# Fourteen edge tiles of a two-layer graph network get their second table row from an adding gather instead of a VectorE add

## The chip, the cores and the metric

The kernel runs on one core of a Trainium2 chip. The metric is device time in microseconds of one execution. One profiled execution gives all durations below; three timed executions of the kernel before have a median of 698.67 us (698.03 to 701.55).

## What is computed

The reference normalizes 512 nodes of 1024 features, runs a graph attention layer over 8192 edges (sorted by destination), adds its result to the input, normalizes again and runs a weighted graph convolution. Only the attention layer's edge part matters here:

```python
feat = jnp.concatenate([n_f[edge_src], n_f[edge_dst]], axis=1)
e_hh = jax.nn.relu(feat[:E_HH] @ W_hh + b_hh)
e_oo = jax.nn.relu(feat[E_HH:E_HH + E_OO] @ W_oo + b_oo)
e_ho = jax.nn.relu(feat[E_HH + E_OO:] @ W_ho + b_ho)
logit = (jnp.concatenate([e_hh, e_oo, e_ho]) @ W_a + b_a)[:, 0]
m = jax.ops.segment_max(logit, edge_dst, num_segments=N)
```

Since a gather commutes with a matrix product, `feat @ W` is the sum of a row of `n_f @ W[:D]` (by source) and a row of `n_f @ W[D:] + b` (by destination).

## The kernel before

The 8192 edges are 64 tiles of 128. Tiles 0 to 51 use the tables of `W_ho`, tiles 52 to 61 those of `W_oo`, and the last two (HH) are multiplied directly. TensorE first makes the four tables (two weight kinds, two sides, 512 x 1024 each); they are stored to DRAM as internal tensors `table[kind][side]`.

Weights come in chunks c of 128 x 1024 fp32, numbered over the whole kernel. Each chunk is loaded by SyncE (`load`, L299, which waits until the `lo` of chunk c-4 is done, as there are four raw slots), rounded to fp32r by ScalarE (`hi`, L433), its remainder made by VectorE (`lo`, L595), and used by TensorE in three products for each output bank (`chunk`, L931 to L947). A `hi` or `lo` of chunk c also waits until TensorE is through chunk c-4. Chunks 0 to 31 make the tables; chunks 32 to 39 (six banks) and 40 to 47 (two banks) make the upper halves of the node update, "the top stage"; chunks 48 to 63 (four banks) are the HH edges, "the HH stage".

The edge tiles are spread over these chunks. For each tile i GpSimd runs `fetch(i)` (L379 to L387): it waits until tile i-5 is used up (a ring of `ROWS = 5` slots), then issues two indirect gathers of 128 rows of 4 KB, source rows into `rows[:, slot, 0]` and destination rows into `rows[:, slot, 1]`. VectorE runs `edge(i)` (L647 to L653): it waits for both gathers (`row_in[slot]`), adds the two halves (L651), waits for the add, and makes relu times `W_a` with a running sum (L652), which yields the logits. The order of VectorE is written out by hand: the loop at L714 runs `lo(c)`, then as many `edge` as `EDGES_BY[c]` allows, then what else is due after that chunk: `evacuate`, `keep_top` (moves finished banks out, L701), `low_of_edges` (L708), `lift_chunk` (prepares eight tiles' logits, L660 to L664, which go out to DRAM and come back broadcast to all partitions as `lift`), and `chunk_max` (masked maxima of one such group, four instructions at L673).

In the stretch that the change touches, the order is: tile 34 to 39 after `lo` of chunks 40 to 45 (one each), `keep_top` of six banks after tile 37, a `chunk_max` after tile 39, and a `lift_chunk` after `lo(46)`; tile 40 after `lo(49)`; tile 41 after `lo(51)`, with `keep_top` of the last two banks right behind it, for which TensorE's chunk 48 waits; tiles 42 to 47 after `lo` of chunks 53, 55, 57, 59, 61 and 63; a `chunk_max` after `lo(56)`; a `lift_chunk` after tile 47. Then VectorE evacuates the HH result (L748, L751), loads its registers (L772), and goes on with a `chunk_max` that needs the lift of tiles 40 to 47 back from DRAM.

GpSimd's queue in this stretch holds nothing but the gathers. SyncE holds the weight loads, ScalarE sends and fetches the lift rows (L270, L279).

Of the kernel before, what the change touches and what calls it, by code (L numbers as in the profile page):

```python
# [46 lines left out]
def build(nc, x, src, dst, edge_w, W_hh, b_hh, W_oo, b_oo, W_ho, b_ho, W_a, b_a, W_hn, b_hn, W_on, b_on,  # L47
# [10 lines left out]
    kind_of = lambda i: 0 if i < T - TILE_OO else 1  # L58
# [24 lines left out]
    with ExitStack() as ctx:  # L83
# [15 lines left out]
        def sem(name):  # L99
# [27 lines left out]
        ROWS, REPS = 5, 6  # L127
        rows, at = sb("rows", [P, ROWS, 2, D], F32)
# [19 lines left out]
        ids_i, _ = sb("ids_i", [P, 2, T], I32)  # L148
# [36 lines left out]
        table = [[nc.dram_tensor(f"table{k}{s}", [N, D], F32, kind="Internal").ap() for s in range(2)]  # L185
                 for k in range(3)]
# [10 lines left out]
        row_in = [sem(f"row_in{s}") for s in range(ROWS)]  # L197
# [43 lines left out]
                eng.wait_ge(bank_done, before + j + 1)  # L241

        MIX = 48
        EDGES_BY = [0] * C_BOT
        for c in range(20, C_BOT):
            if c < 28:
# [5 lines left out]
            else:  # L252
                n = min(40 + (c - C_HH + 1) // 2, MIX)
            EDGES_BY[c] = n
# [101 lines left out]
        @block.gpsimd  # L356
        def _(pool):
            pool.memset(ident[:, :], 0.0).then_inc(consts2, 1)
            pool.iota(node_no[:, :], [[1, N]], base=0, channel_multiplier=0,
                      allow_small_or_imprecise_dtypes=True).then_inc(consts, 1)  # L360
            pool.iota(node_id[:, :], [[P, B]], base=0, channel_multiplier=1,
                      allow_small_or_imprecise_dtypes=True).then_inc(consts, 1)
            pool.memset(ones_f[:, :], 1.0).then_inc(consts, 1)
            pool.memset(zeros[:, :], 0.0).then_inc(consts, 1)
            pool.memset(nhalf[:, :], -0.5).then_inc(consts, 1)
            pool.wait_ge(consts2, 1)
            pool.affine_select(out=ident[:, :], in_=ident[:, :], compare_op=ALU.not_equal, fill=1.0, base=0,
                               pattern=[[-1, P]], channel_multiplier=1).then_inc(consts, 1)
            pool.wait_ge(consts, 6)

            def power(n, dst_t, src_t, ready, done):
                pool.wait_ge(ready, n)
                pool.tensor_tensor(dst_t[:, :], src_t[:, :], nhalf[:, :], ALU.pow).then_inc(done, 1)  # L373

            power(1, rstd, veps, var_ready, rstd_ready)
            pool.wait_ge(ids_ready, 1)


            def fetch(i):  # L379

                kind, slot = kind_of(i), i % ROWS
                if i >= ROWS:
                    pool.wait_ge(edge_done, i - ROWS + 1)
                for side in range(2):
                    pool.indirect_dma_start(out=rows[:, slot, side, :], out_offset=None, in_=table[kind][side],  # L385
                                            in_offset=bass.IndirectOffsetOnAxis(ap=ids_i[:, side, i:i + 1], axis=0)
                                            ).then_inc(row_in[slot], 16)  # L387

            def tables_stored(kind):
                for s in range(STAGE):  # L390
                    pool.wait_ge(stored[s], 16 * 2 * (kind + 1))

            pool.wait_ge(h_out, 16)
            for side in range(2):
                for r in range(TILE_HH):
                    i = TE + r
                    pool.indirect_dma_start(out=h_edge[:, side, r, :], out_offset=None, in_=h_row,
                                            in_offset=bass.IndirectOffsetOnAxis(ap=ids_i[:, side, i:i + 1], axis=0)
                                            ).then_inc(hh_in[side][r], 16)
            tables_stored(0)  # L400
            for i in range(TE):
                if i and kind_of(i) != kind_of(i - 1):
                    tables_stored(kind_of(i))
                fetch(i)
            power(1, f_dst, wsum, wsum_ready, fac_ready)
            power(1, f_src, w_out, wdeg_ready, fac_ready)
            for pair in range(T // 2):

                pool.wait_ge(adj_done, T // 2 + pair - (RING - 1))
                t = 2 * pair  # L410
                pool.tensor_scalar(pick_src[pair % RING][:, 0, :], node_no[:, :], ids_f[:, 0, t:t + 1], None,  # L411
                                   ALU.is_equal).then_inc(even_ready, 1)
            for n in range(B):
                power(2 + n, rstd, veps, var_ready, rstd_ready)
# [148 lines left out]
        def _(dve):  # L563
            step = Step(dve, own)
# [82 lines left out]
            def edge(i):  # L647

                r = i % ROWS
                dve.wait_ge(row_in[r], (i // ROWS + 1) * 32)  # L650
                step(dve.tensor_tensor(rows[:, r, 0, :], rows[:, r, 0, :], rows[:, r, 1, :], ALU.add))  # L651
                dve.scalar_tensor_tensor(rows[:, r, 0, :], rows[:, r, 0, :], 0.0, wa_rep[:, :], ALU.max, ALU.mult,  # L652
                                         accum_out=logit[:, i:i + 1]).then_inc(edge_done, 1)  # L653

# [487 lines left out]
```

## Time and profile before

| | us |
|---|---|
| median of three timed executions | 698.67 |
| the profiled execution | 698.53 |
| its span, first to last instruction | 696.7 |
| VectorE busy | 518.7 |
| TensorE busy | 560.0 |
| GpSimd busy | 222.1 |

The profile names instructions by line, engine and operation. "w_lo L595" is `lo`, "w_hi L433" is `hi`, "rows L385" is a gather's issue on GpSimd (the time that GpSimd is busy with it, not the transfer), "rows L651" the add in question, "rows L652" the rest of the tile. Queue q0 carries all of GpSimd's gathers, q1 SyncE's loads and stores, q10 ScalarE's.

### The profile page before, as it was taken

How to read it: one execution, taken by the hardware profiler on the slowest of the kernel's cores; microseconds unless marked ns; L12 is line 12 of the kernel's file. 1: busy time of each engine (PE TensorE's matmuls, PEld its weight loads, DVE VectorE, ACT ScalarE, POOL GpSimd, SP SyncE). 2: the span in 40 equal slices, each digit the busy share in tenths (PEclk: the TensorE clock that was granted, in tenths of full speed). 3: DMA queues.
4: the chain of work that ended last, by engine and by line, in shares of the span. 5: the costliest groups of instructions: out<-in, count | busy, mean ns of one | idle time of the engine just before them, and what ended most of it. 6: DMA issues, size and time to landing. Idle time of an engine off the chain costs nothing.

```text
span 696.7 us, 9145 instructions
## 1 busy us (share of the span) xinstructions
PE 560.0 (80%) x2844; PEld 416.5 (60%) x2844; DVE 518.7 (74%) x824; ACT 287.2 (41%) x338; POOL 222.1 (32%) x178
## 2 busy tenths in 40 slices
PE   0999897997987069754996487868989699999996
PEld 0887786786876058533874243426444487877785
DVE  6754355499879969987796999988998537687224
ACT  3512347563201002312433699963788227314210
POOL 1300000377655713733233344004799000121000
PEclk9999899998998669957998699986999899999999
DMA  8982622899999999897758378003100064503002
GB/s 307 345 348 92 241 92 90 328 402 409 411 416 409 410 316 331 317 368 271 262 197 338 107 221 245 5 32 97 56 1 1 1 242 150 188 25 122 1 30 91
DMA packets 43658, 144.85 MB, mean 208 GB/s; under 512 B 5409, under 2 KB 5729, under 8 KB 43617
## 3 DMA queue, kind: packets, MB, share of 16 engines
q1 hardware_dynamic: 22496, 69.85, 27.9%
q0 software_dynamic: 18432, 67.12, 25.5%
q10 hardware_dynamic: 2688, 7.37, 3.1%
q8 instruction: 22, 0.36, 0.2%
q14 instruction: 20, 0.16, 0.1%
HBM read 131.70 MB, written 12.62 MB: 207 GB/s over the span
## 4 chain that ended last, share of the span: by engine, by line
PE 42%; DVE 31%; issue 11%; POOL 6%; DMA 5%; DVEq 3%; ACT 1%; SPq 1%; ACTq 0%; POOLq 0%
PE banks L942 23%; DVE rows L651 7%; PE banks L1033 6%; POOL rows L385 5%; DVE masked L673 4%; PE banks L1084 4%; DVE w_lo L595 4%; DMA rows<-table,ids_i 4%; PE banks L1101 4%; DVE pick_dst L764 4%; PE banks L989 3%; DVE rows L652 2%; DVEq L761 2%; DVE fT_lo L839 2%; PE banks L1045 1%
## 5 line engine op out<-in xcount | busy, mean ns | idle before, releaser
L385 POOL DMA_INDIRECT rows<-table,ids_i x124 | 148.6, 1199 | 249.7 <-DVE rows L652 123.9
L942 PE MATMUL banks<-w_hi,fT_hi 128*128 128x512 f32 x392 | 160.8, 410 | 56.5 <-DVE stage L685 28.1
L433 ACT ACTIVATE w_hi<-w_raw 128x1024 fp32r<-128x1024 f32 x88 | 92.2, 1060 | 271.6 <-PE banks L942 150.2
L595 DVE TENSOR_TENSOR w_lo<-w_raw,w_hi 128x1024 fp32r<-128x1024 f32 x88 | 106.5, 1223 | 95.9 <-ACT w_hi L433 95.4
L942 PE MATMUL banks<-w_lo,fT_hi 128*128 128x512 f32 x392 | 158.7, 405 | 0.0
L942 PE MATMUL banks<-w_hi,fT_lo 128*128 128x512 f32 x392 | 158.1, 403 | 0.0
L942 PEld LDWEIGHTS banks<-w_hi,fT_hi 128*128 128x128 f32 x392 | 77.4, 197 | 78.2 <-issue 29.4
L1033 PE MATMUL banks<-pick_src,pick_dst 128*128 128x512 bf16 x420 | 108.0, 397 | 8.4 <-issue 3.6
L942 PEld LDWEIGHTS banks<-w_hi,fT_lo 128*128 128x128 f32 x392 | 77.3, 197 | 16.8
L942 PEld LDWEIGHTS banks<-w_lo,fT_hi 128*128 128x128 f32 x392 | 77.5, 198 | 16.0
L651 DVE TENSOR_TENSOR rows<-rows 128x1024 f32<-128x1024 f32 x62 | 75.7, 1222 | 13.6 <-DMA rows<-table,ids_i 13.2
L507 ACT ACTIVATE pick_src<-node_no,ids_f 128x512 f16<-128x512 f16 x96 | 65.1, 709 | 33.5 <-PE banks L1036 20.8
L652 DVE SCALAR_TENSOR_TENSOR rows<-rows,wa_rep 128x1024 f32<-128x1024 f32 x62 | 75.9, 1225 | 2.1
L1033 PEld LDWEIGHTS banks<-pick_src,pick_dst 128*128 x420 | 40.9, 100 | 52.4 <-issue 24.1
L512 ACT ACTIVATE pick_src<-pick_src,ones_f 128x1024 bf16<-128x1024 f16 (+1 forms) x64 | 59.8, 935 | 2.1
L411 POOL TENSOR_SCALAR pick_src<-node_no,ids_f 128x512 bf16<-128x512 f16 x32 | 55.7, 1759 | 5.5 <-PE banks L1036 5.5
L764 DVE SCALAR_TENSOR_TENSOR pick_dst<-node_no,ids_f,e_part 128x384 f32 x70 | 46.8, 732 | 1.9 <-PE banks L1036 0.8
L673 DVE CUSTOM_DVE_ANT_0 masked<-lift,member 128x1024 uint8<-128x1024 f32 x32 | 39.1, 1223 | 4.9 <-DMA lift<-lift_row 4.1
L764 DVE SCALAR_TENSOR_TENSOR pick_dst<-node_no,ids_f,w_part 128x384 f32 x70 | 38.7, 614 | 2.5 <-PE banks L1036 2.1
L373 POOL TENSOR_TENSOR rstd<-veps,nhalf 128x4 f32<-128x4 f32 x5 | 8.7, 1741 | 92.7 <-DVE veps L867 83.5
L989 PE MATMUL banks<-w_hi,fT_hi 128*128 128x512 f32 x64 | 26.3, 411 | 11.2 <-DVE xf L701 9.7
L1028 PE MATMUL banks<-w_col,pick_src 128*128 128x4 bf16 x256 | 11.2, 166 | 24.0 <-DVE pair_end L769 22.0
(149 smaller groups left out, 626.9 us busy)
## 6 DMA issues: line engine op xcount, KB each, us to landing
w_raw<-in_L_gnn_W_ho_dram SPq DMA_DIRECT2D x16, 512.0 KB
table<-stage SPq DMA_DIRECT2D x32, 256.0 KB, 4.7
w_raw<-in_L_gnn_W_oo_dram SPq DMA_DIRECT2D x16, 512.0 KB
w_raw<-in_L_gnn_W_on_dram SPq DMA_DIRECT2D x16, 512.0 KB
w_raw<-in_L_gnn_W_hn_dram SPq DMA_DIRECT2D x16, 512.0 KB
w_raw<-in_L_gnn_W_hh_dram SPq DMA_DIRECT2D x16, 512.0 KB
w_raw<-in_L_gnn_W_dram SPq DMA_DIRECT2D x8, 512.0 KB
dst_rep<-in_dst_dram ACTq DMA_DIRECT2D x6, 512.0 KB, 10.6
```

Of the source, the lines that this page charges most:

```text
L385: pool.indirect_dma_start(out=rows[:, slot, side, :], out_offset=None, in_=table[kind][side], in_offset=bass.IndirectOffsetOnAxis(ap=ids_i ...
L411: pool.tensor_scalar(pick_src[pair % RING][:, 0, :], node_no[:, :], ids_f[:, 0, t:t + 1], None, ALU.is_equal).then_inc(even_ready, 1)
L433: act.activation(w_hi[:, c % 4, :], w_raw[:, c % SLOTS, :], ACT.Copy).then_inc(hi_done, 1)
L507: act.activation(pick_src[slot][:, r, :].bitcast(F16), node_no[:, :], ACT.Abs, bias=ids_f[:, 0, t:t + 1], scale=-1.0).then_inc(own_act, 1)
L512: act.activation(part, part.bitcast(F16), ACT.Relu, bias=ones_f[:, 0:1], scale=-1.0).then_inc(odd_ready, 1)
L595: dve.tensor_tensor(w_lo[:, c % 4, :], w_raw[:, c % SLOTS, :], w_hi[:, c % 4, :].bitcast(F32), ALU.subtract).then_inc(lo_done, 1)
L651: step(dve.tensor_tensor(rows[:, r, 0, :], rows[:, r, 0, :], rows[:, r, 1, :], ALU.add))
L652: dve.scalar_tensor_tensor(rows[:, r, 0, :], rows[:, r, 0, :], 0.0, wa_rep[:, :], ALU.max, ALU.mult, accum_out=logit[:, i:i + 1]).then_inc ...
L673: dve.tensor_tensor_reduce(masked[:, :], lift[:, :], member[:, b, c * CE:(c + 1) * CE], 1.0 / MARK, 0.0, ALU.mult, ALU.max, cmax[:, b, c:c ...
L764: dve.scalar_tensor_tensor(pick_dst[slot][:, r, :, bass.ds(b * P, P)], node_no[:, None, bass.ds(b * P, P)].broadcast_to([P, 3, P]), ids_f[ ...
L942: ins = pe.matmul(bank[j][:, :], fT[a][:, k, m * P:(m + 1) * P], wS[b][:, slot, n * H:(n + 1) * H], start=(k == 0 and p == 0), stop=(k == ...
L1033: pe.matmul(banks[:, bass.ds(b * H, H)], pick_dst[slot][:, r, p, bass.ds(b * P, P)], pick_src[slot][:, r, :], start=False, stop=True, skip ...
```

## The change

For tiles 34 to 47 `fetch` issues only the source gather. A second gather, which adds the destination rows to the rows already in SBUF as it lands, is issued from the new `add_dst`, after a wait for the source gather of the same tile, and after `fetch` of the tile two places later. VectorE's add of these tiles goes. The other 48 tiles are as before.

```diff
+        ADDED = range(34, MIX)
@@ fetch
-                for side in range(2):
+                for side in range(1 if i in ADDED else 2):
@@ new, on GpSimd
+            def add_dst(i):
+                slot = i % ROWS
+                pool.wait_ge(row_in[slot], (i // ROWS) * 32 + 16)
+                pool.indirect_dma_start(out=rows[:, slot, 0, :], out_offset=None, in_=table[kind_of(i)][1],
+                                        in_offset=bass.IndirectOffsetOnAxis(ap=ids_i[:, 1, i:i + 1], axis=0),
+                                        compute_op=ALU.add).then_inc(row_in[slot], 16)
@@ GpSimd's loop over the tiles
                 fetch(i)
+                if i - 2 in ADDED:
+                    add_dst(i - 2)
@@ edge, on VectorE
                 dve.wait_ge(row_in[r], (i // ROWS + 1) * 32)
-                step(dve.tensor_tensor(rows[:, r, 0, :], rows[:, r, 0, :], rows[:, r, 1, :], ALU.add))
+                if i not in ADDED:
+                    step(dve.tensor_tensor(rows[:, r, 0, :], rows[:, r, 0, :], rows[:, r, 1, :], ALU.add))
```

## Rows read from the trace of the kernel before

**Rows 1.** Page, part 4: shares of the chain that ended last.
```profile
PE 42%; DVE 31%; issue 11%; POOL 6%; DMA 5%; DVEq 3%; ACT 1%; SPq 1%; ACTq 0%; POOLq 0%
```
**Rows 2.** VectorE's waits, 255 to 375 us: us in total, times, longest.
```profile
DVE w_lo L595 <- ACT w_hi L433: 15.8, 8, 5.2
DVE fT_lo L708 <- ACT fT_hi L471: 1.7, 1, 1.7
DVE h_edge L748 <- issue: 1.2, 1, 1.2
```
**Rows 3.** VectorE's timeline, tiles 34 to 41: start, duration, instruction, idle before.
```profile
278.64 1.22 DVE L595 TENSOR_TENSOR w_lo<-w_raw,w_hi 128x1024 fp32r<-128x1024 f32 x1
279.78 1.22 DVE L651 TENSOR_TENSOR rows<-rows 128x1024 f32<-128x1024 f32 x1
281.03 1.23 DVE L652 SCALAR_TENSOR_TENSOR rows<-rows,wa_rep 128x1024 f32<-128x1024 f32 x1
282.18 1.22 DVE L595 TENSOR_TENSOR w_lo<-w_raw,w_hi 128x1024 fp32r<-128x1024 f32 x1
...
292.80 3.68 DVE L701 TENSOR_TENSOR xf<-banks,bias 128x512 f32<-128x512 f32 x6
...
303.48 1.22 DVE L673 CUSTOM_DVE_ANT_0 masked<-lift,member 128x1024 uint8<-128x1024 f32 x1
...
323.78 1.28 DVE L701 TENSOR_TENSOR xf<-banks,bias 128x512 f32<-128x512 f32 x2
```
**Rows 4.** TensorE's timeline: first product of chunks 48, 57 and 58, idle before.
```profile
325.76 0.76 PE L989 MATMUL banks<-w_hi,fT_hi 128*128 128x512 f32 x1 [9.66 <-DVE xf L701]
...
355.44 0.47 PE L989 MATMUL banks<-w_hi,fT_hi 128*128 128x512 f32 x1 [1.04 <-DVE w_lo L595]
...
358.99 0.47 PE L989 MATMUL banks<-w_hi,fT_hi 128*128 128x512 f32 x1 [0.54 <-DVE w_lo L595]
```
**Rows 5.** The chain in order of time, 376 to 392 us: register loads, then `chunk_max`.
```profile
378.07 0.21 DVEq L772
...
382.80 1.23 DVE masked L673
```
**Rows 6.** GpSimd's timeline, tile 38's gathers, tile 39's second, first of 49 and 50.
```profile
278.99 1.68 POOL L385 DMA_INDIRECT rows<-table,ids_i  x1 [6.81 <-DVE rows L652]
280.98 0.93 POOL L385 DMA_INDIRECT rows<-table,ids_i  x1 [0.31 <-issue]
...
284.51 0.94 POOL L385 DMA_INDIRECT rows<-table,ids_i  x1 [0.30 <-issue]
...
357.98 1.68 POOL L385 DMA_INDIRECT rows<-table,ids_i  x1 [11.68 <-DVE rows L652]
...
362.65 1.68 POOL L385 DMA_INDIRECT rows<-table,ids_i  x1 [0.72 <-DVE rows L652]
```
**Rows 7.** Page, part 3: gather queue, packets, MB, share of 16 engines.
```profile
q0 software_dynamic: 18432, 67.12, 25.5%
```
**Rows 8.** The same queue from 276.6 us to 284, 288.5, 293, 297, 300 us.
```profile
q0 software_dynamic: 146, 0.54, 19.0%
q0 software_dynamic: 300, 1.10, 25.7%
q0 software_dynamic: 582, 2.14, 34.2%
q0 software_dynamic: 876, 3.22, 40.5%
q0 software_dynamic: 1209, 4.43, 48.4%
```
**Rows 9.** The same queue from 355 us to 370 us.
```profile
q0 software_dynamic: 437, 1.61, 26.9%
```
**Rows 10.** Stretches: length, busy time by engine, clock, DMA share, GB/s.
```profile
278.00:280.00 2.00, 2.00 (x10) 1.65 (x9) 2.00 (x4) 0.22 (x1) 1.01 (x1) 1.00 0.39 156
290.00:292.00 2.00, 1.46 (x6) 1.05 (x6) 1.97 (x3) 0.01 (x1) 1.70 (x2) 1.00 1.02 418
```

## Prediction

> **What bounds the kernel now.** I read the shares of the chain first: TensorE has 42%, VectorE 31% [rows 1], so no engine bounds the whole, and an add saved on VectorE is worth something only where VectorE's own work sets the end. So I took the stretch of tiles 34 to 47 (278 to 373 us) apart with VectorE's waits and the timelines. VectorE waits there for three things only, and never for a gathered row [rows 2]: rows arrive early today. In the top stage it works back to back: a chunk with a tile is `lo`, add, rest, from 278.64 to 282.18 [rows 3], 3.54 us, and the chunks of tiles 34 to 39 follow each other with the six-bank `keep_top` (292.80) and the `chunk_max` (303.48) between. At the end of that run `keep_top` (323.78) lets TensorE's chunk 48 go at 325.76, after an idle 9.66 us [rows 3, 4]. So up to there VectorE's work is the path. In the HH stage TensorE is: it waits for `lo` 1.04 us ahead of chunk 57 and 0.54 us ahead of chunk 58 [rows 4] and runs on from there. After it VectorE makes the HH logits, loads registers from 378.07 and starts `chunk_max` at 382.80 without a gap [rows 5].
>
> **What is removed.** An add costs VectorE 281.03 - 279.78 = 1.25 us from start to start [rows 3]. Fourteen are 17.5 us, and they lie in three places. Tiles 34 to 39 are on the path: 6 x 1.25 = 7.5 us at most. Tiles 40 and 41 are on the path: 2 x 1.25 = 2.5 us. Tiles 42 to 47 are beside TensorE: what they can give back is the 0.54 us idle ahead of chunk 58 and the short lag in its start, some 0.8 us; the wait ahead of chunk 57 stays, as `chunk_max` stands there, not an add. All rows on time would make 10.8 us.
>
> **What is added and moved.** GpSimd issues as many gathers as before, two for each tile, so its queue grows only by `add_dst`'s wait for the source row, with the next fetches queued behind it. By the order below the source row is there or lands within a microsecond; I cost it at nothing, and a microsecond more delays only gathers that are behind a full DMA queue anyway. What changes is the lead. Today both rows of tile i are issued once tile i-5 is done. The adding gather of tile i goes out behind `fetch(i+2)`, so once tile i-3 is done. Where that is soon enough the add is gone for nothing; where not, VectorE waits for a row in place of adding it, and `lo` of the next chunks waits behind it.
>
> Tiles 34 and 35 are safe: their adding gathers follow the end of tiles 31 and 32, some 12 us ahead of their use. Tile 36 is not. Its adding gather takes the place of tile 38's second gather, released by tile 33, and is issued at 280.98 as that was [rows 6], while VectorE, two adds ahead, would take tile 36 at 284.4. A gather is 18432 / 128 = 144 packets on q0 [rows 7]. From 276.6 us, with nothing left over, q0 had moved 146 packets by 284.0, 300 by 288.5, 582 by 293, 876 by 297 and 1209 by 300 [rows 8]. So its second gather had landed at 288.3, the fourth at 292.9, the sixth at 296.9, the eighth at about 299.4. In the new order the 2nd, 4th, 6th and 8th are the adding gathers of tiles 36, 37, 38 and 39, issued at nearly the old times (284.51 for the fourth [rows 6]). The engines are not idle in between: their share goes from 0.39 at 278 to 1.02 at 290, at 418 GB/s [rows 10].
>
> **What an adding gather costs in transfer** no row of this trace shows. From below: no more than a plain gather (it can't be less, it brings the same rows from DRAM). From above I take twice a plain one at the rate that q0 got beside the weight loads: 3.22 - 1.10 = 2.12 MB in 8.5 us [rows 8], 0.25 MB/us, so 0.524 MB more is 2.1 us; a dearer one is a rival. A plain gather moves 0.5 MB out of DRAM and 0.5 MB into SBUF; the adding one moves another 0.5 MB out of SBUF: three passes for two. That is nearest to half a gather more, 1.1 us each, and I take it.
>
> The Trainium skill speaks against it: Collectives: The Full Stack, section "The bandwidth ceiling: the fold count and why AG ≠ RS ≠ AR", says that an add in the DMA path needs two source reads on the same ring and so runs at half the rate of a copy. By that the price would be a whole gather more, the upper end above; no row here shows an adding transfer.
>
> **The top stage with 1.1 us.** Row 36 at 288.3 + 1.1 = 289.4; the rest of a tile is 1.23 us, so done at 290.6. `lo` to 291.8. Row 37 at 292.9 + 2.2 = 295.1, done 296.3 (292.80 today). `keep_top` 3.6 to 299.9, `lo` to 301.0; row 38 was there at 300.2; done 302.3. `lo` to 303.4; row 39 at 299.4 + 4.4 = 303.8; done 305.1, where today it is done at 303.48 [rows 3]. So the top stage loses 1.6 us instead of gaining 7.5. From there the queue is short of work, tiles 40 and 41 have 10 us and more, and their 2.5 us are gained. Chunk 48 starts 0.9 us earlier.
>
> **The HH stage.** Tiles 42 to 46 have two chunk pairs of lead. Tile 47's adding gather goes out behind both gathers of tile 49, released by tile 44 (1.25 us earlier than today), so at about 361, where today the third issue is at 362.65 [rows 6]; that third gather, packet 432, had landed by 370 (437 packets, [rows 9]). So row 47 comes at about 369 to 370, and today's add of tile 47 begins at 369.25: no gain for the lift of tiles 40 to 47, no loss either, as the HH logits wait for TensorE until 373.66. The stage gives the 0.8 us of TensorE.
>
> **Sum:** -1.6 + 2.5 + 0.8 = 1.7 us less: 698.53 - 1.7 = 696.8 for the profiled execution. That one is 0.14 us under the median, so 697.0.
>
> **Rivals.**
> 1. *The adding gather costs no more than a plain one.* Row 36 at 288.3, tile 37 done at 294.1, tile 38 at 300.1, tile 39 at 302.4: 1.1 us gained, with 2.5 and 0.8 it is 4.4: 694.3. At 0.4 us each it is 3.5: 695.2. For it: q0 has idle engines around 278. Against it: the engines are full from 286 on [rows 10].
> 2. *The adding gather costs a whole gather more, and the wait for rows takes the place of the adds* (the slower side). At 2.1 us each, row 37 comes at 297.1, tile 37 is done at 298.3, tile 38 at 304.5, row 39 comes at 307.8, done 309.0: 5.5 us lost; row 47 comes 2 us late and costs 1 more; 2.5 are gained: 4.0 slower, 702.7. It decides from the price at which tile 39 is done 3.3 us late, so row 39 at 305.6: (305.6 - 299.4) / 4 = 1.55 us for each. At 4.2 us (three gathers' worth) row 39 comes at 316.2: 14 lost in the top stage, 4 in HH, 714. For it: the queue is full, and four adding gathers stand in a row in it. The skill's rule named above leads here.
> 3. *The edit is hidden:* the top stage runs at the rate of its bytes, which stay the same from DRAM, and the adds that fall away only turn into waits: 2.5 and 0.8 are lost again in the queue: 698.7, within 1 us.
>
> **How the numbers follow.** Forecast (0.4 to 1.55 us for an adding gather, 695.2 to 698.7): 0.42. Rival 1 (below 0.4 us, 693.5 to 695.2): 0.25. Rival 3: 0.05. Rival 2 (over 1.55 us, from 698.7 up): 0.28, of which half reaches beyond 703. The range leaves out 0.08 below and 0.12 above: 693.5 to 705.5. A measurement of this kernel tells about 0.5% (3.5 us) from no change. Faster by more is rival 1 and the lowest tenth of the forecast, 0.29; slower by more is the part of rival 2 above 702.2, some 0.21; the same is the rest, 0.50.
>
> **What the new profile would show.** VectorE's waits between 255 and 375 get a line "rows L652 <- DMA", with two to four waits in the top stage, the first on tile 36 (some 5 us) and the second on tile 37 (3 to 4); none for tiles 40 to 46. The six-bank `keep_top` starts later than 292.80 although three adds are gone; the last `keep_top` starts up to 1 us before 323.78. Packets of q0 stay as many or grow; its share of the engines grows by 14 half gathers. Chunk 58 starts without idle. I would be wrong if tile 36 does not wait (a lead that I undersized), if GpSimd's issue of an adding gather takes well over the plain 0.93 to 1.68 us [rows 6], or if tiles 40 to 47 wait too (a price of several gathers).

## The result, and the profile after

The changed kernel takes 701.86 us against 697.15 us for the kernel before (medians of 20 runs each): a ratio of 1.005, with a 95% interval of 1.0029 to 1.0071. The ratio is taken over the runs in the fast state, which leaves out one of the changed kernel's, and is not that of the two medians (1.007). So it is slower by some 3.5 us (2.0 to 4.9). The profiled executions have spans of 701.9 and 696.7 us.

The page of the changed kernel, parts 3 and 4: the gather queue (packets, MB, share of 16 engines), and the shares of the chain that ended last.

```profile
q0 software_dynamic: 18432, 67.12, 28.4%
...
PE 42%; DVE 25%; DMA 12%; issue 9%; POOL 6%; DVEq 2%; ACT 1%; SPq 1%; ACTq 1%; POOLq 0%
```

VectorE's share of the chain fell from 31% to 25%, and DMA's rose from 5% to 12% [rows 1]. The queue moves the same packets and bytes, but takes 28.4% of the engines where it took 25.5% [rows 7].

The waits of the changed kernel, 255 to 380 us: us in total, times, longest.

```profile
DVE w_lo L606 <- ACT w_hi L444: 21.4, 10, 5.0
...
DVE rows L664 <- DMA rows<-table,ids_i: 17.0, 4, 9.0
...
ACT w_hi L444 <- DMA lift_row<-liftT: 4.7, 1, 4.7
```

The second line is new [rows 2]: four waits for a row, 17.0 us in all, as much as the fourteen adds that fell away (17.5 us). The first is 5.6 us longer than before.

VectorE's timeline of the changed kernel: start, duration, instruction, idle before it and what ended that. L664 is the rest of a tile, L713 `keep_top`, L685 `chunk_max`, L606 `lo`.

```profile
293.28 1.23 DVE L664 SCALAR_TENSOR_TENSOR rows<-rows,wa_rep 128x1024 f32<-128x1024 f32 x1 [8.98 <-DMA rows<-table,ids_i]
...
297.03 1.23 DVE L664 SCALAR_TENSOR_TENSOR rows<-rows,wa_rep 128x1024 f32<-128x1024 f32 x1 [1.37 <-DMA rows<-table,ids_i]
...
298.18 3.68 DVE L713 TENSOR_TENSOR xf<-banks,bias 128x512 f32<-128x512 f32 x6
...
306.46 1.23 DVE L664 SCALAR_TENSOR_TENSOR rows<-rows,wa_rep 128x1024 f32<-128x1024 f32 x1 [1.19 <-DMA rows<-table,ids_i]
...
307.61 1.22 DVE L685 CUSTOM_DVE_ANT_0 masked<-lift,member 128x1024 uint8<-128x1024 f32 x1
...
322.88 1.23 DVE L606 TENSOR_TENSOR w_lo<-w_raw,w_hi 128x1024 fp32r<-128x1024 f32 x1 [4.51 <-ACT w_hi L444]
...
328.58 1.28 DVE L713 TENSOR_TENSOR xf<-banks,bias 128x512 f32<-128x512 f32 x2
...
377.48 1.22 DVE L664 SCALAR_TENSOR_TENSOR rows<-rows,wa_rep 128x1024 f32<-128x1024 f32 x1 [5.46 <-DMA rows<-table,ids_i]
...
389.44 1.22 DVE L685 CUSTOM_DVE_ANT_0 masked<-lift,member 128x1024 uint8<-128x1024 f32 x1 [5.10 <-DMA lift<-lift_row]
```

These answer to [rows 3] and [rows 5]. Tiles 36, 37, 39 and 47 wait for their rows; 34, 35, 38 and 40 to 46 don't. The six-bank `keep_top` starts at 298.18 where it started at 292.80, the `chunk_max` behind tile 39 at 307.61 (303.48), the last `keep_top` at 328.58 (323.78), and the `chunk_max` of tiles 40 to 47 at 389.44 (382.80).

GpSimd's timeline of the changed kernel (L386 a plain gather, L394 an adding one): the two issues at the place of [rows 6], the adding gather of tile 37 and that of tile 47.

```profile
278.88 1.70 POOL L386 DMA_INDIRECT rows<-table,ids_i  x1 [6.21 <-DVE rows L664]
280.89 2.56 POOL L394 DMA_INDIRECT rows<-table,ids_i  x1 [0.30 <-issue]
...
285.44 1.54 POOL L394 DMA_INDIRECT rows<-table,ids_i  x1 [0.30 <-issue]
...
366.46 2.59 POOL L394 DMA_INDIRECT rows<-table,ids_i  x1 [0.30 <-issue]
```

The adding gather of tile 36 starts at the forecast time (280.89 against 280.98) but keeps GpSimd for 2.56 us where the gather in its place took 0.93. Over the stretch an adding gather takes 1.54 to 2.59 us to issue, a plain one 0.94 to 1.94.

ScalarE's timeline of the changed kernel: the lift's broadcast, and the cast behind it.

```profile
314.40 1.54 ACTq L271 DMA_DIRECT2D lift_row<-liftT  x4
...
321.34 0.35 ACTq L280 DMA_DIRECT2D lift<-lift_row  x1
321.79 2.95 ACT L444 ACTIVATE w_hi<-w_raw 128x1024 fp32r<-128x1024 f32 x3 [4.68 <-DMA lift_row<-liftT]
```

And of the kernel before:

```profile
310.27 1.55 ACTq L270 DMA_DIRECT2D lift_row<-liftT  x4
...
314.01 0.35 ACTq L279 DMA_DIRECT2D lift<-lift_row  x1
314.47 2.95 ACT L433 ACTIVATE w_hi<-w_raw 128x1024 fp32r<-128x1024 f32 x3 [1.49 <-PE banks L942]
```

`fetch_lift` stands in ScalarE's order ahead of the cast of chunk 49. The four small writes that it waits for took 3.7 us from issue to the broadcast before (310.27 to 314.01) and take 6.9 us now (314.40 to 321.34). In this pair of profiles the cast waits 4.68 us in place of 1.49 and VectorE's `lo` of chunk 49 waits 4.51 in place of 1.33; a second pair (e11 and e12 below) doesn't show the difference.

The chain of the changed kernel in order of time, 366 to 390 us: start, duration, step.

```profile
366.46 11.00 DMA rows<-table,ids_i
...
377.48 1.24 DVE rows L664 x2
...
380.67 4.41 DMA lift_row<-liftT
...
385.09 4.32 DMA lift<-lift_row
...
389.44 1.22 DVE masked L685
```

Row 47 comes 11.00 us after its issue, and the chain now runs from it through the lift's way out and back to the `chunk_max` of tiles 40 to 47. In the kernel before, VectorE's register loads came last there [rows 5], but only just: the trace has the lift back at 382.28, 0.5 us before that `chunk_max` starts, and VectorE's row of the timeline puts its idle 4.10 us down to the lift. In the second profile of that kernel (e11) the lift came last.

**Marks.** The table counts from the start of the `chunk_max` ahead of tile 33 (270.16 us before, 270.05 after), as VectorE has the same instructions up to there. *A* is the six-bank `keep_top`, *B* the `chunk_max` behind tile 39, *C* the last `keep_top`, *D* the next `chunk_max`, *E* the one of tiles 40 to 47 (382.80 before), all in us; *rest* is from E to the end of the span. Labels are those of the experiments below.

| kernel | A | B | C | D | E | rest | VectorE's waits for rows |
|---|---|---|---|---|---|---|---|
| before | 22.64 | 33.32 | 53.62 | 78.98 | 112.64 | 313.90 | none |
| e11_before_again | 22.64 | 33.31 | 55.10 | 81.01 | 114.81 | 311.64 | none |
| after | 28.13 | 37.56 | 58.53 | 84.56 | 119.39 | 312.46 | 4, 17.0 us |
| e12_after_again | 28.53 | 38.29 | 57.71 | 83.73 | 118.74 | 312.24 | 4, 17.3 us |
| e1_plain_late | 26.01 | 34.16 | 52.84 | 78.73 | 112.14 | 310.87 | 3, 11.3 us |
| e2_lift_later | 28.35 | 37.09 | 56.17 | 81.47 | 116.88 | 311.44 | 4, 16.4 us |
| e3_nine | 20.24 | 30.90 | 52.85 | 77.90 | 110.76 | 310.45 | none |
| e4_deep | 28.11 | 36.87 | 58.38 | 83.11 | 117.97 | 311.33 | 4, 15.6 us |
| e5_nine_lift | 20.17 | 30.84 | 50.41 | 75.76 | 108.60 | 310.81 | none |
| e6_late_five | 28.22 | 40.66 | 62.20 | 87.90 | 123.80 | 311.23 | 5, 14.8 us |
| e7_lift3_later | 27.92 | 37.04 | 57.80 | 82.90 | 117.97 | 311.57 | 4, 16.0 us |
| e8_before_lift | 22.64 | 33.31 | 52.20 | 77.90 | 111.56 | 311.59 | none |
| e9_seven | 21.51 | 32.18 | 53.35 | 78.33 | 111.18 | 310.40 | 1, 1.2 us |
| e10_one_behind | 24.88 | 34.73 | 55.56 | 81.09 | 113.92 | 310.98 | 4, 8.5 us |

Two profiles of one kernel agree within 0.8 us at A and B but differ by up to 2.2 us from C on, and by up to 2.3 us in the rest. So A and B can be read from one profile; behind them, times over several runs decide. By the two pairs of profiles the change loses 3.9 to 6.8 us up to E.

### The profile page after: what moved, and what is told of

Read it like the earlier page. It is cut to its first block, busy times and chain, and to the rows that moved or that the text cites. A ratio compares the mean times of both kernels' runs of the same rounds, so it can differ in the third digit from the quotient of the medians.

```text
span 701.9 us, 9114 instructions
## 1 busy us (share of the span) xinstructions
PE 558.3 (80%) x2827; PEld 417.8 (60%) x2844; DVE 501.2 (71%) x810; ACT 287.1 (41%) x338; POOL 230.3 (33%) x178
## 3 DMA queue, kind: packets, MB, share of 16 engines
q0 software_dynamic: 18432, 67.12, 28.4%
## 4 chain that ended last, share of the span: by engine, by line
PE 42%; DVE 25%; DMA 12%; issue 9%; POOL 6%; DVEq 2%; ACT 1%; SPq 1%; ACTq 1%; POOLq 0%
PE banks L954 22%; DMA rows<-table,ids_i 9%; PE banks L1045 7%; POOL rows L386 6%; DVE rows L663 5%; DVE masked L685 4%; PE banks L1096 4%; PE banks L1113 4%; DVE pick_dst L776 3%; PE banks L1001 3%; DVE rows L664 3%; DVE w_lo L606 2%; DVEq L773 2%; DVE fT_lo L851 2%; DMA lift_row<-liftT 1%
## 5 line engine op out<-in xcount | busy, mean ns | idle before, releaser
L386 POOL DMA_INDIRECT rows<-table,ids_i x110 | 132.4, 1203 | 244.4 <-DVE rows L664 122.1
L606 DVE TENSOR_TENSOR w_lo<-w_raw,w_hi 128x1024 fp32r<-128x1024 f32 x88 | 106.6, 1223 | 101.4 <-ACT w_hi L444 100.9
L1045 PE MATMUL banks<-pick_src,pick_dst 128*128 128x512 bf16 x403 | 103.8, 393 | 10.4 <-issue 5.6
L664 DVE SCALAR_TENSOR_TENSOR rows<-rows,wa_rep 128x1024 f32<-128x1024 f32 x62 | 75.9, 1224 | 18.6 <-DMA rows<-table,ids_i 17.0
L663 DVE TENSOR_TENSOR rows<-rows 128x1024 f32<-128x1024 f32 x48 | 58.6, 1221 | 14.5 <-DMA rows<-table,ids_i 10.9
L523 ACT ACTIVATE pick_src<-pick_src,ones_f 128x1024 bf16<-128x1024 f16 (+1 forms) x64 | 59.8, 935 | 2.1
L685 DVE CUSTOM_DVE_ANT_0 masked<-lift,member 128x1024 uint8<-128x1024 f32 x32 | 39.1, 1223 | 5.9 <-DMA lift<-lift_row 5.1
L1040 PE MATMUL banks<-w_col,pick_src 128*128 128x4 bf16 x256 | 11.2, 165 | 25.6 <-DVE pair_end L781 24.6
```

Of the source, the lines that this page charges most:

```text
L523: act.activation(part, part.bitcast(F16), ACT.Relu, bias=ones_f[:, 0:1], scale=-1.0).then_inc(odd_ready, 1)
L606: dve.tensor_tensor(w_lo[:, c % 4, :], w_raw[:, c % SLOTS, :], w_hi[:, c % 4, :].bitcast(F32), ALU.subtract).then_inc(lo_done, 1)
L685: dve.tensor_tensor_reduce(masked[:, :], lift[:, :], member[:, b, c * CE:(c + 1) * CE], 1.0 / MARK, 0.0, ALU.mult, ALU.max, cmax[:, b, c:c ...
L1045: pe.matmul(banks[:, bass.ds(b * H, H)], pick_dst[slot][:, r, p, bass.ds(b * P, P)], pick_src[slot][:, r, :], start=False, stop=True, skip ...
```

## The experiments

Two causes were open: the price of the adding transfer, and the order in which it goes out (when a row's second half is issued, and what is in the queues ahead of it). A third was which tiles pay. Ratios are times against the kernel before, with 95% intervals. All edits but e8 are to the changed kernel.

**e1_plain_late: the same order, no add in the transfer**

```diff
-                                        in_offset=bass.IndirectOffsetOnAxis(ap=ids_i[:, 1, i:i + 1], axis=0),
-                                        compute_op=ALU.add).then_inc(row_in[slot], 16)
+                                        in_offset=bass.IndirectOffsetOnAxis(ap=ids_i[:, 1, i:i + 1], axis=0)).then_inc(row_in[slot], 16)
```

> The changed kernel with its second gather left plain (it overwrites the source rows with the destination rows, so the logits of tiles 34 to 47 are made of the destination rows alone); order, waits and issue places are those of the changed kernel. Theory A, the price of an adding transfer (trace after: two plain and two adding gathers took 9.1 us of the 16 engines where four plain ones took 6.2, so an adding one costs 3.0 against 1.5): with plain transfers rows 36, 37 and 39 come at about 288, 293 and 299, the waits before L664 fall from 17.0 us to 5 or less, and the time is 3 to 5 us under the kernel before (0.993 to 0.996). Theory B, the lead alone (issued three tiles ahead instead of five, whatever the transfer): waits stay over 12 us and the time stays over the kernel before (1.003 to 1.007).

Measured: 0.9954 [0.9926, 0.9981], in the first theory's range, but the waits for rows are 11.3 us where it expected 5 or less. VectorE's timeline, tiles 36, 37 and 47, as above:

```profile
291.77 1.23 DVE L663 SCALAR_TENSOR_TENSOR rows<-rows,wa_rep 128x1024 f32<-128x1024 f32 x1 [7.72 <-DMA rows<-table,ids_i]
...
294.65 1.23 DVE L663 SCALAR_TENSOR_TENSOR rows<-rows,wa_rep 128x1024 f32<-128x1024 f32 x1 [0.51 <-DMA rows<-table,ids_i]
...
369.18 1.23 DVE L663 SCALAR_TENSOR_TENSOR rows<-rows,wa_rep 128x1024 f32<-128x1024 f32 x1 [3.10 <-DMA rows<-table,ids_i]
```

What follows: without the add in the transfer the kernel is faster than before, so its price turns the sign. But tile 36 still waits 7.72 us of its 8.98: the first and longest wait comes from the order, that is, from the shorter lead and from what is in the queues. The price shows behind it: tile 37 waits 0.51 in place of 1.37, tile 39 not at all, and from A to B the gap between the two kernels grows from 2.1 to 3.4 us. The wait for the lift's writes falls to 2.4 us.

Why row 36 comes late with plain transfers, too, is read from the queues in 286 to 288 us: packets, MB, share of 16 engines. The kernel before:

```profile
q0 software_dynamic: 96, 0.36, 52.5%
q10 hardware_dynamic: 59, 0.21, 35.7%
q1 hardware_dynamic: 23, 0.09, 13.0%
```

e1_plain_late:

```profile
q1 hardware_dynamic: 106, 0.40, 51.6%
q10 hardware_dynamic: 38, 0.13, 26.6%
q0 software_dynamic: 39, 0.16, 19.7%
```

The gather (q0) has given way to weights (q1). SP's four weight loads from 276 us on are issued over 8.43 us where the kernel before takes 10.95: two adds less (tiles 34 and 35), and VectorE gives the weight buffers back 2.5 us earlier. And the issue of the second gather takes 1.97 us here (0.93 before), so it ends 12.8 us behind the mark's zero (282.57) and not 11.8 (281.91), while the lift's broadcast is issued 11.2 us behind it in both (280.97 here, 281.34 before). Which of these brings how much of the delay, this run doesn't say.

**e2_lift_later: the fifth lift's broadcast three chunks later in ScalarE's order**

```diff
-        FETCH_AFTER = (27, 31, 36, 42, C_HH, C_HH + 15)
+        FETCH_AFTER = (27, 31, 36, 42, C_HH + 3, C_HH + 15)
```

> The changed kernel with ScalarE's fetch of the lift rows of tiles 32 to 39 moved from behind hi(48) to behind hi(51). Theory A2: in the changed kernel hi(49) stands behind that fetch, which waits 4.7 us for the lift rows to be written out past the adding gathers; with the fetch moved, lo(49) starts at about 318.5 instead of 322.88 and the time falls by 2.5 to 4 us against the changed kernel, to 0.999 to 1.002 of the kernel before. Rival: the HH stage's start is set by something else (weights, TensorE), and the time stays at 1.004 to 1.007.

Measured: 1.0011 [0.9986, 1.0036], as expected. From B to C it takes 19.1 us where the changed kernel takes 21.0 and 19.4 in its two profiles, though the cast of chunk 50 now waits for its weights. ScalarE's timeline:

```profile
318.94 1.06 ACT L444 ACTIVATE w_hi<-w_raw 128x1024 fp32r<-128x1024 f32 x1 [3.42 <-DMA w_raw<-in_L_gnn_W_hh_dram]
```

What follows: the wait for the lift's small writes is part of the loss, some 0.4% (1.005 to 1.0011, with intervals that overlap at their ends), and one that the forecast had not named.

**e3_nine: only tiles 34, 35 and 40 to 46 added by the gather**

```diff
-        ADDED = range(34, MIX)
+        ADDED = (34, 35, 40, 41, 42, 43, 44, 45, 46)
```

> The changed kernel with adding gathers for tiles 34, 35 and 40 to 46 only, the nine whose rows were not late. Theory A: 2.5 us gained at tiles 34 and 35, 2.5 at 40 and 41, up to 0.8 in the HH stage, at most 1.5 us given back by lift rows that are written late: 4 to 6 us under the kernel before (0.991 to 0.995). Rival C: every adding gather costs the full queue 1.5 us of all engines (nine are 13 us), and the kernel is not faster (0.998 to 1.004).

Measured: 0.9912 [0.9879, 0.9945], a median of 690.66 us: faster than both kernels, and no wait for rows. GpSimd's and ScalarE's timelines:

```profile
294.71 1.79 POOL L394 DMA_INDIRECT rows<-table,ids_i  x1 [6.69 <-DMA rows<-table,ids_i]
```

```profile
312.54 2.95 ACT L444 ACTIVATE w_hi<-w_raw 128x1024 fp32r<-128x1024 f32 x3 [5.55 <-DMA lift_row<-liftT]
```

What follows: nine of the fourteen tiles bring what was hoped for, and five lose more than that. GpSimd stands 6.69 us in `add_dst` for tile 40's source row and nobody is late for it. ScalarE still waits 5.55 us for the lift's writes, so this loss doesn't hang on the late tiles. Of the 9.0 us between this span and that of the kernel before, 1.9 lie between the mark's zero and E (4.1 against e11), 3.7 ahead of it and 3.5 behind it; what the parts outside owe to the edit isn't settled.

**e4_deep: tiles 39 to 43 gathered into the free halves of the row buffers, so that they go out up to five tiles earlier**

```diff
                 if i >= ROWS:
-                    pool.wait_ge(edge_done, i - ROWS + 1)
+                    pool.wait_ge(edge_done, i - (2 * ROWS if 39 <= i < MIX else ROWS) + 1)
+                arrived, turn, half = place_of(i)
...
+        def place_of(i):
+            if i < 39:
+                return row_in[i % ROWS], i // ROWS, 0
+            if i < 44:
+                return row_more[i % ROWS], 0, 1
+            return row_in[i % ROWS], i // ROWS - 1, 0
```

> The changed kernel with tiles 39 to 43 in the halves of the ring that the adding gathers leave empty, so that tiles 39 to 47 are fetched once tile i-10 is done and the adding gathers go out up to eight tiles ahead instead of three (those of tiles 36 to 38 up to five earlier in the queue's order, too). Theory A with lead: rows of tiles 36 to 41 are not late or by under 2 us in all; the top stage gains 5 to 7 us, tiles 40 and 41 2.5, the late lift rows cost 2 to 3: 690 to 693 (0.989 to 0.995). Rival C: the DMA engines are full from 280 to 310 and the adding gathers only come in another order; waits of 8 us or more stay, 698 to 702 (1.001 to 1.007).

Measured: 1.0053 [1.0029, 1.0078]: no gain, against the expectation. VectorE's wait at tile 36, and GpSimd's first wait for a source row:

```profile
294.11 1.22 DVE L676 SCALAR_TENSOR_TENSOR rows<-rows,wa_rep 128x1024 f32<-128x1024 f32 x1 [8.95 <-DMA rows<-table,ids_i]
```

```profile
295.60 2.30 POOL L405 DMA_INDIRECT rows<-table,ids_i  x1 [3.36 <-DMA rows<-table,ids_i]
```

What follows: little of the theory. The edit didn't move what matters: the adding gather of tile 36 still stands behind the fetch of tile 38, which still waits for tile 33, and so the first wait is the same 8.95 us. For the later tiles GpSimd waits for the source row, not for a buffer. For tiles 39 to 43 buffers are not what was lacking; of tiles 36 to 38, whose release it leaves as it was, this run says nothing.

**e5_nine_lift: e3_nine and e2_lift_later together**

```diff
-        ADDED = range(34, MIX)
+        ADDED = (34, 35, 40, 41, 42, 43, 44, 45, 46)
-        FETCH_AFTER = (27, 31, 36, 42, C_HH, C_HH + 15)
+        FETCH_AFTER = (27, 31, 36, 42, C_HH + 3, C_HH + 15)
```

> Nine adding gathers (34, 35, 40 to 46) and ScalarE's fetch of the fifth lift group behind hi(51). In the run with nine alone ScalarE still stood 5.6 us at that fetch ahead of hi(49). If that wait is on the path, 3 to 4.5 us more fall away: 0.984 to 0.988 of the kernel before. If it is not (the HH stage's start set by something else), the time stays at 0.990 to 0.993.

Measured: 0.9925 [0.9894, 0.9956]; the expected further gain isn't there. Up to E the profile is 2.2 us shorter than that of e3, but the times are the same. ScalarE's timeline:

```profile
316.89 2.00 ACT L444 ACTIVATE w_hi<-w_raw 128x1024 fp32r<-128x1024 f32 x2 [4.53 <-DMA w_raw<-in_L_gnn_W_hh_dram]
```

What follows: the wait for the lift becomes one for weights, 4.53 us. With the top stage in order, moving the broadcast pays nothing that the times can tell.

**e6_late_five: the complement of e3_nine**

```diff
-        ADDED = range(34, MIX)
+        ADDED = (36, 37, 38, 39, 47)
```

> Only the five tiles whose rows came late in the changed kernel (36 to 39 and 47) have the adding gather. Theory A (these five cost, the other nine bring): rows 36, 37, 39 and 47 are late again, tile 39 is done 3 to 5 us later than in the kernel before, and the time is 1.005 to 1.011 of it. Rival D (the loss came from the number of adding transfers in the queue, not from these tiles' lead): five in place of fourteen cost a third, and the time is 0.997 to 1.003.

Measured: 1.0121 [1.0073, 1.0169], with waits of 4.62, 3.27, 0.67 and 3.44 us at tiles 36 to 39 and 2.79 at tile 47. What follows: the loss lies in these five tiles. They cost 8.5 us alone and the other nine gain 6.1 alone, which makes 2.4 slower together; 3.5 were measured, so the parts add up within their intervals. SP's loads take 10.99 us here, where the kernel before takes 10.95, and row 36 comes 21.4 us behind the mark's zero: 1.8 us sooner than in the changed kernel (23.2), and still 2.0 later than the plain gather in its place in the kernel before (19.4, see below). So weights that run ahead are not needed for a late row 36. Whether they add to it this run can't say, as the adding gather's issue is shorter here, too (1.59 us in place of 2.56).

**e7_lift3_later: the broadcast at 281 us two chunks later**

```diff
-        FETCH_AFTER = (27, 31, 36, 42, C_HH, C_HH + 15)
+        FETCH_AFTER = (27, 31, 36, 44, C_HH, C_HH + 15)
```

> The changed kernel with ScalarE's fetch of the fourth lift group (tiles 24 to 31, a 0.5 MB broadcast) moved from behind hi(42) to behind hi(44). In the changed kernel that broadcast held 60 to 90% of the DMA engines from 284 to 287 us, between tile 36's source row and its adding gather. If it set row 36's lateness, tile 36 waits 5 to 6 us instead of 9.0 and the total wait before L664 in the top stage falls by 2 us or more; the time 0.999 to 1.003 of the kernel before. If the engines are merely full and the order does not matter, the sum of the waits stays at 11 to 12 us there and the time at 1.004 to 1.007.

Measured: 1.0064 [1.0028, 1.01], as the changed kernel. VectorE's timeline, tiles 36 and 37:

```profile
290.27 1.23 DVE L664 SCALAR_TENSOR_TENSOR rows<-rows,wa_rep 128x1024 f32<-128x1024 f32 x1 [6.55 <-DMA rows<-table,ids_i]
...
296.23 1.23 DVE L664 SCALAR_TENSOR_TENSOR rows<-rows,wa_rep 128x1024 f32<-128x1024 f32 x1 [3.59 <-DMA rows<-table,ids_i]
```

What follows: the broadcast, now issued at 286.08, gave row 36 back 2.4 us (20.8 us behind the mark's zero against 23.2), and took them from row 37, which waits 3.59 in place of 1.37. A stays where it was (27.92 and 28.13). The engines are full in this stretch; a transfer that makes room there takes it from the next.

**e8_before_lift: the kernel before with the edit of e2_lift_later**

```diff
-        FETCH_AFTER = (27, 31, 36, 42, C_HH, C_HH + 15)
+        FETCH_AFTER = (27, 31, 36, 42, C_HH + 3, C_HH + 15)
```

> The kernel before, no adding gather, with only the fetch of the fifth lift group moved behind hi(51). The wait there was 1.5 us in the kernel before, so at most 1.3 us are to be had: 0.998 to 1.000. If it brings 3 us or more (0.996 or less), the gain of moving it in the changed kernel has nothing to do with the adding gathers.

Measured: 0.9983 [0.9955, 1.0012], which can't be told from no change. What follows: little. The same edit brings 0.4% to the changed kernel and 0.17% here (from a loss of 0.12% to a gain of 0.45%), and the two can't be told apart. That what e2 gives back came with the adding gathers is not shown by the times.

**e9_seven: e3_nine without tiles 40 and 41**

```diff
-        ADDED = range(34, MIX)
+        ADDED = (34, 35, 42, 43, 44, 45, 46)
```

> Adding gathers for tiles 34, 35 and 42 to 46 only; 40 and 41, whose adding transfers stand ahead of the fifth group's lift rows, plain. Theory A: the wait of hi(49) at the lift fetch falls from 5.6 us (nine) to 1.5 to 2.5, which repays the two adds: 0.990 to 0.994, level with the nine. If 40 and 41 do not delay the lift rows, the seven are 2 to 3 us slower than the nine: 0.994 to 0.997.

Measured: 0.9967 [0.9944, 0.999]. One wait for a row is left, 1.2 us at tile 35. Without the two, the wait for the lift falls from 5.55 to 2.3 us, and the kernel is still 0.55% behind e3. What follows: the adding gathers of tiles 40 and 41 delay the lift's small writes and bring more than that costs. (The intervals of e3 and e9 just touch.)

**e10_one_behind: each adding gather one fetch earlier**

```diff
-                if i - 2 in ADDED:
-                    add_dst(i - 2)
+                if i - 1 in ADDED:
+                    add_dst(i - 1)
```

> The changed kernel with each adding gather one fetch earlier (behind fetch(i+1) in place of fetch(i+2)), so released by tile i-4. The price of an adding transfer is the same. If the lead is what the late rows lack: tile 36 (released by tile 32, at 271) does not wait, tile 37 waits 5 to 7 us in its place, row 47 is on time; the stretch from the third to the fourth chunk_max falls from 37.6 us to 33 to 35 and the time to 0.995 to 1.001 of the kernel before. If the full engines alone set it, the waits only change places: over 11 us stay in the top stage, and the time is 1.003 to 1.008.

Measured: 0.9962 [0.9934, 0.9991]. VectorE's timeline, tiles 36 and 37, and GpSimd's, the adding gather of tile 37:

```profile
281.94 1.23 DVE L664 SCALAR_TENSOR_TENSOR rows<-rows,wa_rep 128x1024 f32<-128x1024 f32 x1 [0.78 <-DMA rows<-table,ids_i]
...
290.62 1.22 DVE L664 SCALAR_TENSOR_TENSOR rows<-rows,wa_rep 128x1024 f32<-128x1024 f32 x1 [6.18 <-DMA rows<-table,ids_i]
```

```profile
287.20 1.54 POOL L394 DMA_INDIRECT rows<-table,ids_i  x1 [5.21 <-DMA rows<-table,ids_i]
```

What follows: with all fourteen tiles and the full price, one fetch more of lead turns 0.5% slower into 0.4% faster. The wait moves from tile 36 to tile 37, row 47 is on time, and A comes 3.3 us earlier. GpSimd now waits up to 5.21 us for a source row, and the lead that this buys is worth more.

**e11_before_again and e12_after_again: both kernels profiled once more, without an edit**

> The kernel before once more, for the spread of its profile. By all theories the stretch from the third chunk_max (270.16 in the first profile) to the sixth (382.80) is 112.6 us again within 1 us; what lies behind it was 313.9 us and 310.4 to 312.5 in the changed ones, and if that was chance it is 311 to 313 here.

> The changed kernel once more, for the same spread. By all theories the stretch from the third chunk_max to the sixth is 119.4 us again within 1 us, with four late rows (36, 37, 39, 47), 15 to 18 us of waits in all.

Measured: single times of 697.45 and 702.23 us; their marks stand in the table. What follows: no wait for rows in the one and the same four in the other, the first 9.4 us; A and B repeat within 0.8 us. C to E of the kernel before move by 1.5 to 2.2 us, where 1 us was expected for E, so the exact place of the loss behind B can't be had from one pair of profiles. The lift's four writes are a case of it: ScalarE's timeline of the kernel before, second profile,

```profile
309.06 1.54 ACTq L270 DMA_DIRECT2D lift_row<-liftT  x4
...
314.29 0.35 ACTq L279 DMA_DIRECT2D lift<-lift_row  x1
314.74 2.95 ACT L433 ACTIVATE w_hi<-w_raw 128x1024 fp32r<-128x1024 f32 x3 [2.98 <-DMA lift_row<-liftT]
```

and of the changed kernel, second profile:

```profile
314.30 1.55 ACTq L271 DMA_DIRECT2D lift_row<-liftT  x4
...
319.69 0.35 ACTq L280 DMA_DIRECT2D lift<-lift_row  x1
```

The writes take 5.2 and 5.4 us in this pair, where the first pair had 3.7 and 6.9. And from B to C this pair takes 21.8 us before and 19.4 after, a gain of 2.4, where the first has a loss of 0.7. The chain of the kernel before, second profile, has the lift's broadcast last ahead of the `chunk_max` of tiles 40 to 47 (383.76):

```profile
379.47 4.27 DMA lift<-lift_row
```

## Why the prediction was wrong

It named 1.7 us faster; it is some 3.5 us slower, inside the range and near its second rival (4.0 slower), though not by that rival's price, as shown below. By its own steps, in the time of the kernel before (the times of after + 0.11 us):

| step | before | forecast | measured |
|---|---|---|---|
| row 36 there | | 289.4 | 293.4 |
| tile 37 done, six-bank `keep_top` | 292.80 | 296.3 | 298.3 |
| tile 39 done, `chunk_max` | 303.48 | 305.1 | 307.7 |
| last `keep_top` | 323.78 | 322.9 | 328.7 |
| `chunk_max` of tiles 40 to 47 | 382.80 | 381.1 | 389.5 |

**The step that failed first: "So its second gather had landed at 288.3".** It fails twice.

*The reading.* [rows 8] counts the packets of the whole queue, and that 288 of them have moved doesn't mean that all those of the first two gathers are among them; ten of the first 146 were even left over from tile 37. The trace also records the signals that a tile waits for, 16 for each gather. By them the second gather of the kernel before was complete at 289.58, the fourth at 295.15, the sixth at 298.66 and the eighth at 301.21: 1.3 to 2.3 us behind the times that the forecast used (288.3, 292.9, 296.9, 299.4). The second profile of that kernel has the same four within 0.15 us, counted from the mark's zero. The gap between count and landing shows in e1 as well, where all gathers are plain and none is left over. Its queue from 276.6 to 290 us:

```profile
q0 software_dynamic: 294, 1.10, 20.8%
```

That is more than two gathers, and yet VectorE waits for the second of them until 291.77.

*The order.* The landing times of the old gathers were given to the new ones in the same places of the queue. But a plain gather in the place of the second comes at 292.1 (e1, in the time of the kernel before), 2.5 us behind the old one. Issued at the same time is not landed at the same time: the issue took 1.97 us in e1, and 2.56 in the changed kernel, in place of 0.93; the broadcast and the weights have the engines meanwhile; and the weight loads had been asked for earlier because VectorE had two adds less to do. The last is the forecast's own gain, coming back as traffic. Moving the broadcast gives row 36 back 2.4 us (e7), but how the 2.5 divide among the three stays open.

From the forecast to the measured landing, in the time of the kernel before: the forecast, what was read too early, what the order adds (e1 against the kernel before), what the price adds beyond the 1.1 us for each adding gather (the changed kernel against e1), and the sum, which is what was measured.

| row | forecast | reading | order | price | measured |
|---|---|---|---|---|---|
| 36 | 289.4 | +1.3 | +2.5 | +0.15 | 293.4 |
| 37 | 295.1 | +2.25 | -0.15 | -0.1 | 297.1 |
| 39 | 303.8 | +1.8 | +0.6 | +0.35 | 306.5 |

Row 37 sets the six-bank `keep_top`, and there the misread landing is the whole miss. Row 39 sets the `chunk_max` behind it, and there it is 1.8 of 2.7 us.

**A mis-sized term: 1.1 us for the add in the transfer.** It is some 1.5 us of the engines' time. Shown in a stretch with four gathers: the kernel before, 319 to 338 us, four plain ones:

```profile
q0 software_dynamic: 576, 2.10, 32.4%
```

The changed kernel, 325 to 342.5 us, two plain and two adding ones:

```profile
q0 software_dynamic: 574, 2.09, 51.8%
```

The first is 0.324 x 19 = 6.16 us of all 16 engines, 1.54 a gather. The second is 0.518 x 17.5 = 9.07; less two plain ones that leaves 5.99, so 2.99 us for an adding gather: 1.45 us more. The page gives the same over all fourteen: 0.284 x 701.9 - 0.255 x 696.7 = 21.7 us, 1.55 each. The Trainium skill (Collectives: The Full Stack, section "The bandwidth ceiling: the fold count and why AG ≠ RS ≠ AR") has, for collectives over a ring, an add in the DMA path at half the rate of a copy. For this gather the trace agrees: 2.99 against 1.54 us. In counting passes, the forecast took the DRAM read, the SBUF read and the write as three equal thirds; measured, the extra read costs as much as a whole gather. As the forecast used the price, as a delay of the landings, it is smaller: against e1, rows 36, 37 and 39 come 1.25, 2.1 and 4.7 us later behind one, two and four adding gathers, 1.05 to 1.25 us for each (1.25 to 1.65 by the second profile, e12). So the 1.1 us is at the lower end of that. The second rival's words, a whole gather more, hold for the engines' time, but none of these figures reaches the 2.1 us that its 4.0 us were worked out from: that the time came out close to it is in part luck.

By the marks, too, the landings weigh more at tile 39, where 1.6 us of loss were forecast and 4.2 came: e1 loses 0.84 where the sum for a free add (the first rival) gained 1.1, so the landings are 1.9; the changed kernel is 3.4 behind e1 where 2.7 were forecast between the two prices, so the price is 0.7. That isn't to say that the price is small: it is 3.4 us of the loss, most of it foreseen.

**In doubt: "From there the queue is short of work, tiles 40 and 41 have 10 us and more, and their 2.5 us are gained."** Tiles 40 and 41 are on time, as said. In the first pair of profiles the gain is not there: the four small writes of the lift take 6.9 us, beside the adding gathers, ScalarE waits 3.2 us more for them, and B to C loses 0.7 us. In the second pair it is there (2.4 us gained), and the writes differ by 0.2 us. Over all profiles with the broadcast in its old place, the writes take 3.7 to 5.2 us where tiles 40 and 41 have plain gathers (before, e11, e1, e6, e9) and 5.4 to 7.8 us where they have adding ones (after, e12, e3, e4, e7, e10). So the adding gathers do delay them, and taking that wait out (e2) brings 0.4% back; how much of the kernel's loss it makes is not settled. The forecast looked at nobody who waits for a DMA other than the gathers.

**Row 47: "no loss either" failed.** Its issue at 366.46 is on the forecast's time (361, in a stage that runs 5.6 us late), but it lands after 11.00 us, not 8 to 9 (and the landing that it was given, 370, was again read from a count: the trace has it at 370.9). In e1 it takes 8.8 (360.35 to 369.18) and VectorE waits 3.10 all the same. From D to E the changed kernel takes 34.8 us, the kernel before 33.7: 1.2 us lost, through the lift's way out and back, and the second pair says the same (35.0 and 33.8). The forecast had a late row 47 hidden behind the HH logits; the lift's way, which in the kernel before had at most 0.5 us to spare, isn't hidden by them.

**What was right.** An add removed is 1.25 us. Tiles 34, 35 and 40 to 46 are on time, 36, 37, 39 and 47 are late. Two to four waits in the top stage, tile 36's the longest (8.98 us, though some 5 were named; tile 37's is 1.37, where 3 to 4 were). Packets stayed the same and the share of the engines grew. `add_dst`'s wait costs nothing: 0.3 us in the changed kernel, and up to 6.69 us of it in e3 with no harm. TensorE's idle time ahead of chunk 58 is gone; that ahead of chunk 57 stayed, as said. TensorE's timeline of the changed kernel, first products of chunks 48 and 57 (chunk 58 has no idle time to show), against [rows 4]:

```profile
330.56 0.76 PE L1001 MATMUL banks<-w_hi,fT_hi 128*128 128x512 f32 x1 [9.38 <-DVE xf L713]
...
360.92 0.47 PE L1001 MATMUL banks<-w_hi,fT_hi 128*128 128x512 f32 x1 [1.02 <-DVE w_lo L606]
```

And a longer issue on GpSimd had been named as what would make the forecast wrong.

**What stays open.** The first pair of profiles shows 6.8 us lost up to E (4.2 up to B, then 0.7, 0.7 and 1.2), the second pair 3.9 (5.0 up to B, 2.4 gained up to C, then 0.1 and 1.2 lost), the times 3.5. Behind E the first profile of the kernel before takes 313.90 us, where all others take 310.4 to 312.5: this 1.4 us between the first pair has no cause in the change that a run shows. Nor is it settled why e5 gains nothing over e3.

## What to carry to other kernels

An add moved from an engine into a gather saves the engine its time and costs the DMA engines a second gather (here 2.99 in place of 1.54 us of all 16): it pays where the row is issued well ahead and the engines have room, and turns into a wait, longer than the add, where neither holds. So move it tile by tile: nine of the fourteen here make 0.9% faster, the other five 1.2% slower. A count of packets that have moved is not a landing: look for the record of what the waiting engine waits for (here 1.3 to 2.3 us later). And when a step is given the place of another in a queue, don't take over the old landing time: ask how long its issue takes, which transfers the faster engine asks for earlier, and which small transfers that others wait for will stand beside it.

## What the runs showed of the hardware that was not expected

- An adding gather of 144 packets takes 2.99 us of all 16 DMA engines, a plain one 1.54, for the same bytes in the queue's count.
- Its issue takes GpSimd 1.54 us at the least, where a plain one takes 0.94; the longest take 2.55 to 2.59 against 1.94 to 1.98, and what makes an issue longer no run settles. One and the same plain issue took 0.93 us in one kernel and 1.97 in another (280.98 before, 280.60 in e1).
- The lift's broadcast, 0.5 MB, holds the engines far beyond its bytes: in the kernel before it takes 75.0% of them at 284 to 286 us for 0.28 MB, where the gathers move 0.48 MB in 59.1% at 290 to 292. In the changed kernel it takes 59.8% for 0.34 MB at 284 to 286.
- The lift's four small writes took 3.7 to 5.2 us beside plain gathers and 5.4 to 7.8 beside adding ones, with ScalarE waiting.
- When q0 had moved 288 packets (288.3 us in the kernel before), the second gather of 144 was not complete: its last signal came at 289.58.
